# State inputs of a selective scan scaled token-major and turned back by the matrix engine, decays in SBUF, and new engine orders

## The chip, the cores and the metric

The kernel runs on one Trainium2 chip, on all 8 cores. Each core works alone: cores 2b and 2b+1 take batch b of four, the odd one its second half of the tokens with the first half computed again for what is carried over. The metric is device time in microseconds of the slowest core, one launch.

## The reference

The input is 4 x 1024 tokens x 128 channels, float32. Four blocks follow one another, each `x = x + layernorm(f(layernorm(x)))`:

- linear attention with 16 heads of 8, a running sum over the tokens of k times v;
- a mixture of 16 experts (top 2) with a shared one;
- a selective scan with 256 channels and 16 states, which is where the change lies;
- a mixture of 8 experts of 341 hidden units (top 2).

The scan, cut to what matters:

```python
A = -jnp.exp(A_log)                                   # 256 channels x 16 states
delta = jax.nn.softplus(x @ Wd1.T @ Wd2_w.T + Wd2_b)
Bm = x @ WB.T                                         # tokens x 16
Cm = x @ WC.T
def step(h, inp):
    x_l, d_l, B_l, C_l = inp
    h = jnp.exp(d_l[:, :, None] * A) * h + (d_l * x_l)[:, :, None] * B_l[:, None, :]
    return h, jnp.einsum('ben,bn->be', h, C_l)
```

## The kernel before, in words

Tokens go in two groups of 512 (g = 0 the carried half, g = 1 the core's own). In the scan block channels lie on the partitions, in two halves h of 128, and tokens along the free axis. Every engine runs one list of steps written out by hand, `ORDER`, and waits on semaphores only; a step that waits holds up everything behind it on its engine. PSUM has eight banks of 512 float32 columns.

For the carried half only the state at its end is needed (`entry`). Per state n: ScalarE writes the powers exp(A_n x later delta) (`power`, line 997); the sum over tokens of power x B_n x dx is made by VectorE with an accumulating product (`gather`, line 1384). Three forms of the middle product stand beside one another. In `SUMMED` states VectorE first multiplies the row B_n, spread over all partitions by PE, with dx (`weigh_row`, line 1393). In `PRODUCTS` GpSimd multiplies power and dx (line 682) and the gather brings the B row in. In `SPREAD` PE makes dx x B_n at once: dx is turned token-major (`turn_dx`, line 1774), GpSimd makes a diagonal matrix of B_n for each 128 tokens (`diagonal`, line 690), and the product with it turns dx back to channels, scaled (`spread_dx`, line 1788).

For the own half, per state n: PE spreads row B_n into PSUM (`spread_B`, line 1725), ScalarE copies it to SBUF (`copy_B`, 1028), GpSimd multiplies it with dx (`input_product`, 704), ScalarE writes the decay into PSUM (`decay`, 1009), VectorE scans, one instruction for each half (`scan_step`, 1408). Then the state is multiplied with the row C_n, by VectorE (1419) or for five states by GpSimd (715) from a copy (1038), and PE adds the product into `S_SUM` by products with the identity (`add_state`, 1735), with the D term at its start (1732) and the skip product between (1720). `last` and `gate` end the stage on VectorE.

Of the kernel before, what the change touches and what calls it, by code (L numbers as in the profile page):

```python
# [86 lines left out]
def due(count):  # L87
# [10 lines left out]
        ('normalize', 0), ('zT', 0), ('features', 0), ('normalize', 1), ('normalize', 2), ('zT', 1), ('features', 1),  # L98
        ('zT', 2), ('qT', 0), ('normalize', 3), ('normalize', 4), ('split', 0, 0), ('split', 0, 1), ('features', 2),
        ('split', 0, 2), ('qT', 1), ('zT', 3), ('features', 3), ('split', 0, 3), ('qT', 2), ('normalize', 5),  # L100
        ('normalize', 6), ('oT', 0), ('zT', 4), ('zT', 5), ('qT', 3), ('oT', 1), ('normalize', 7), ('features', 4),
        ('features', 5), ('oT', 2), ('oT', 3), ('qT', 4), ('const', 0), ('result', 0), ('zT', 6), ('zT', 7),
        ('features', 6), ('qT', 5), ('qT', 6), ('oT', 4), ('features', 7), ('moe_norm', 0), ('split', 0, 4),
        ('split', 0, 5), ('split', 0, 6), ('prep', 0, 0, 0), ('oT', 5), ('qT', 7), ('const', 1), ('prep', 0, 0, 1),
        ('oT', 6), ('silu', 0, 0, 0), ('silu', 0, 0, 1), ('split', 0, 7), ('split', 0, 8), ('silu', 0, 0, 2),
        ('oT', 7), ('weights', 0, 0), ('silu', 0, 0, 3), ('result', 1), ('silu', 0, 0, 4), ('silu', 0, 0, 5),
        ('silu', 0, 0, 6), ('moe_norm', 1), ('silu', 0, 0, 7), ('prep', 0, 1, 0), ('prep', 0, 1, 1),
        ('silu', 0, 0, 8), ('sum', 0, 0), ('silu', 0, 1, 0), ('weights', 0, 1), ('silu', 0, 1, 1),
        ('moe_result', 0, 0), ('silu', 0, 1, 2), ('silu', 0, 1, 3), ('silu', 0, 1, 4), ('sprep', 0, 0),
        ('sprep', 0, 2), ('silu', 0, 1, 5), ('silu', 0, 1, 6), ('sprep', 0, 3), ('sprep', 0, 4), ('silu', 0, 1, 7),  # L110
        ('silu', 0, 1, 8), ('sprep', 0, 6), ('sprep', 0, 7), ('sprep', 0, 8), ('sum', 0, 1), ('BT',), ('power', 0),
        ('moe_result', 0, 1), ('power', 1), ('power', 2), ('dxT', 0), ('dxT', 1), ('sprep', 1, 0), ('sprep', 1, 2),
        ('power', 3), ('power', 4), ('power', 5), ('power', 6), ('power', 7), ('power', 8), ('sprep', 1, 4),
        ('power', 9), ('power', 10), ('power', 11), ('sprep', 1, 7), ('power', 12), ('split', 1, 0), ('power', 13),
        ('sprep', 1, 6), ('power', 14), ('sprep', 1, 8), ('sprep', 1, 9), ('B', 0), ('power', 15), ('decay', 0),
        ('B', 1), ('B', 2), ('C', 1), ('decay', 1), ('B', 3), ('decay', 2), ('B', 4), ('decay', 3), ('decay', 4),
        ('B', 5), ('split', 1, 1), ('split', 1, 2), ('split', 1, 3), ('split', 1, 4), ('split', 1, 5), ('B', 6),
# [1779 lines left out]
```

## Time and profile before

| | us |
|---|---|
| median of 3 runs | 278.4 |
| the three runs | 267.65, 278.4, 281.71 |
| profiled execution, span of the slowest core (core 2) | 265.2 |
| profiled execution, spans of the other cores | 261.0 to 264.6 |
| the run nearest above the profiled span | 267.65 |
| PE, VectorE, ScalarE, GpSimd busy in the span | 234.7, 205.1, 167.6, 155.8 |

The span runs from the first to the last instruction on a core; a run's time has some microseconds around it. The profile doesn't list the profiled execution's own time beside its span, so it is set to the run nearest above, 2.45 us more. Names in the profile: PE is the matrix engine and PEld its weight loads, DVE is VectorE, ACT ScalarE, POOL GpSimd, SP the queue of transfers.

### The profile page before, as it was taken

How to read it: one execution, taken by the hardware profiler on the slowest of the kernel's cores; microseconds unless marked ns; L12 is line 12 of the kernel's file. 1: busy time of each engine (PE TensorE's matmuls, PEld its weight loads, DVE VectorE, ACT ScalarE, POOL GpSimd, SP SyncE). 2: the span in 40 equal slices, each digit the busy share in tenths (PEclk: the TensorE clock that was granted, in tenths of full speed). 3: DMA queues.
4: the chain of work that ended last, by engine and by line, in shares of the span. 5: the costliest groups of instructions: out<-in, count | busy, mean ns of one | idle time of the engine just before them, and what ended most of it. 6: DMA issues, size and time to landing. Idle time of an engine off the chain costs nothing.

```text
span 265.2 us, 3456 instructions; the slowest of 8 cores (261.0 to 265.2 us)
## 1 busy us (share of the span) xinstructions
PE 234.7 (89%) x912; PEld 140.7 (53%) x912; DVE 205.1 (77%) x458; ACT 167.6 (63%) x362; POOL 155.8 (59%) x155
## 2 busy tenths in 40 slices
PE   6989979989999999889785876778998999999991
PEld 2346646765577544555562433344464765677750
DVE  4548797996988769778889999998977766545654
ACT  3266449655564476889999687665746444757632
POOL 4376658241115002578468999999942003899992
PEclk9999999999999999999997699979999999999997
DMA  4980000000000001600000000000000002333101
GB/s 104 254 235 3 2 2 1 0 2 1 0 0 0 1 2 24 244 2 0 0 0 0 4 1 0 0 0 0 0 2 1 0 1 89 91 90 89 30 0 40
DMA packets 6472, 8.74 MB, mean 33 GB/s; under 512 B 2163, under 2 KB 5043, under 8 KB 6454
## 3 DMA queue, kind: packets, MB, share of 16 engines
q1 hardware_dynamic: 6454, 8.53, 11.2%
q8 instruction: 7, 0.11, 0.2%
q14 instruction: 11, 0.09, 0.1%
HBM read 8.27 MB, written 0.26 MB: 32 GB/s over the span
## 4 chain that ended last, share of the span: by engine, by line
PE 56%; DVE 14%; ACT 12%; issue 8%; POOL 6%; DMA 2%; SPq 1%; POOLq 0%; DVEq 0%; ACTq 0%
PE PS L1626 8%; DVE mh L1408 7%; PE PS L1541 7%; PE PS L1545 6%; PE PS L1542 6%; PE PS L1735 6%; ACT mpow L997 4%; PE PS L1476 4%; POOL routed_parts L732 3%; PE PS L1603 2%; DVE mP L1419 2%; PE PS L1465 2%; ACT L756 2%; POOL akv L651 1%; PE PS L1523 1%
## 5 line engine op out<-in xcount | busy, mean ns | idle before, releaser
L1408 DVE TENSOR_TENSOR_SCAN mh<-PS,entry,mdB 128x512 f32<-128x512 f32 x32 | 38.7, 1265 | 0.8 <-ACT PS L1009 0.8
L704 POOL TENSOR_TENSOR mdB<-mdx,ys 128x1024 f32<-128x1024 f32 x16 | 37.4, 2363 | 2.0 <-DVE mdx L1358 1.4
L1321 DVE TENSOR_TENSOR hidden<-PS,silu 128x512 f32<-128x512 f32 x40 | 26.9, 684 | 14.6 <-ACT silu L886 9.4
L1541 PE MATMUL PS<-z,wsplit 128*128 128x512 f32 x80 | 36.3, 454 | 0.1
L1330 DVE TENSOR_TENSOR hidden<-PS,hidden 128x512 f32<-128x512 f32 x38 | 25.6, 686 | 9.0 <-PE PS L1603 8.6
L1725 PE MATMUL PS<-mparts,pickr 128*128 128x512 f32 x42 | 21.2, 573 | 12.7 <-ACT ys L1028 4.8
L886 ACT ACTIVATE silu<-PS 128x512 f32<-128x512 f32 x40 | 22.9, 591 | 14.7 <-PE PS L1545 14.6
L1542 PE MATMUL PS<-z,wsplit 128*128 128x512 f32 x80 | 31.6, 395 | 0.0
L1545 PE MATMUL PS<-z,wsplit 128*128 128x512 f32 x80 | 31.6, 395 | 0.0
L1735 PE MATMUL PS<-mP,ident 128*128 128x512 f32 x60 | 28.1, 609 | 0.0
L1009 ACT ACTIVATE PS<-mdl,aneg 128x512 f32<-128x512 f32 x32 | 21.9, 690 | 9.7 <-DVE mh L1408 9.7
L725 POOL TENSOR_TENSOR wsplit<-raw,wsplit 128x256 fp32r<-128x256 f32 x31 | 22.4, 734 | 5.9 <-ACT wsplit L833 5.9
L1626 PE MATMUL PS<-hidden,raw 128*128 128x512 f32 x52 | 25.4, 594 | 0.0
L651 POOL TENSOR_TENSOR akv<-aphi,av 128x1024 f32<-128x1024 f32 x8 | 15.6, 1950 | 10.7 <-DVE aphi L1187 10.6
L1465 PE MATMUL PS<-onesb 128*128 128x512 bf16 x65 | 19.1, 448 | 1.6 <-DVE bias L1156 1.6
L1725 PEld LDWEIGHTS PS<-mparts,pickr 128*128 128x128 f32 x42 | 8.3, 207 | 22.6 <-DVE mP L1419 7.0
L1541 PEld LDWEIGHTS PS<-z,wsplit 128*128 128x128 f32 x80 | 15.2, 189 | 7.1 <-issue 3.4
L682 POOL TENSOR_TENSOR mdB<-mpow,mdx 128x1024 f32<-128x1024 f32 x6 | 14.2, 2366 | 7.0 <-ACT mpow L997 5.8
L1735 PEld LDWEIGHTS PS<-mP,ident 128*128 128x128 f32 x60 | 11.9, 198 | 12.1 <-issue 11.3
L732 POOL TENSOR_TENSOR routed_parts<-hidden,routed_parts 128x512 fp32r<-128x512 f32 x14 | 17.8, 1291 | 0.1
L724 POOL TENSOR_TENSOR third_plane<-raw,third_plane 128x128 fp32r<-128x128 f32 x14 | 6.5, 461 | 18.4 <-ACT wsplit L833 18.4
L756 ACT ACT_TABLE_LOAD x13 | 16.7, 1283 | 0.9 <-PEq L1890 0.7
(207 smaller groups left out, 523.2 us busy)
## 6 DMA issues: line engine op xcount, KB each, us to landing
raw<-in_wm SPq DMA_DIRECT2D x10, 576.0 KB, 6.2
wtaps<-in_taps_wide SPq DMA_DIRECT2D x1, 512.0 KB, 4.3
X<-in_x SPq DMA_DIRECT2D x1, 256.0 KB, 5.0
out_x<-X SPq DMA_DIRECT2D x2, 128.0 KB, 1.9
X<-in_x SPq DMA_DIRECT2D x1, 192.0 KB, 3.8
wqkv<-in_wqkv SPq DMA_DIRECT2D x1, 192.0 KB, 2.8
raw<-in_wm SPq DMA_DIRECT2D x1, 192.0 KB, 2.4
wskip<-in_wskip SPq DMA_DIRECT2D x1, 128.0 KB, 5.8
```

What stands on the lines that cost most here:

```text
L704: pool.tensor_tensor(mdB[:, kk % 3], mdx[:, 1], mBs[n % 2].rearrange("p (o t) -> p o t", o=1).to_broadcast([P, 2, GW]), ALU.mult).then_inc ...
L732: pool.tensor_tensor(routed_slot(j, 1), buf["hidden"][:, kth(m, g, k) % HIDDEN, :], routed_slot(j, 0).bitcast(F32), ALU.subtract).then_inc ...
L1321: dve.tensor_tensor(buf["hidden"][:, kk % HIDDEN, :], bank(M_UP[kk % 2]), buf["silu"][:, kk % 2, :], ALU.mult)\
L1330: dve.tensor_tensor(h, bank(M_ROW), h, ALU.mult).then_inc(f["weighted_ready"], 1)
L1408: dve.tensor_tensor_scan(mh[:, n % 3, h, :], bank(S_DEC[h]), mdB[:, kk % 3, h, :], entry[:, h, n:n + 1], ALU.mult, ALU.add).then_inc(MAM[" ...
L1465: mm(bank(k), onesb[:, :], onesb[:, :].rearrange("p (o t) -> p o t", o=1).to_broadcast([P, 4, P]), start=True, stop=True)
L1541: mm(dst, w[0], x[:, 0], start=start, stop=False)
L1542: mm(dst, w[1], x[:, 0], start=False, stop=False)
L1545: return mm(dst, w[0], x[:, 1], start=False, stop=stop)
L1626: mm(bank(M_SUM), raw[:, s, b, 2, :], buf["hidden"][:, kk % HIDDEN, :], start=(k == 0), stop=(k == B - 1)).then_inc(f["block_added"], 1)
L1725: return mm(bank(k), pickr[:, j:j + 1].to_broadcast([P, P]), mparts[:, g, :], start=True, stop=True)
L1735: r = mm(bank(S_SUM[h]), ident[:, :], mP[:, weighed_slot(n), h, :], start=False, stop=(h == 1 and n == ADDED[-2]))
```

## The change

Both halves get their inputs dx x B_n from PE, for all 16 states. dx and B of both groups are turned token-major. There B_n is one number for each partition and tile, so the scaling of a state is either a product of the turned dx with it (1024 columns, by GpSimd, or in four pieces by ScalarE for own states 1, 5, 9, 13) and PE turns that back by eight transposes, or a diagonal matrix (512 columns) and eight products with it, as `spread_dx` did. `DIAGONAL` says which: 13 states of the carried half, 6 of the own. Three slots in SBUF hold what is scaled (`scaled`, in place of `mdB`); the carried half's inputs have two pairs of PSUM banks, the own half's one pair, so input n, half h, waits for scan n-1, half h. Decays lie in SBUF, two of them, and so can be written two states ahead. Powers all lie in a ring of three. B rows, their copies, row products and power products go. GpSimd makes seven output products instead of five, from two copies of C and two slots. Attention's output is turned by an instruction marked as a transpose. All five orders change, those of attention and of the expert blocks too; the weight splits of the last block's first nine pieces are spread over the scan block, and the warm-up products ahead of the carried half go.

```diff
-DECAYS = 3
-SUMMED = (0, 3, 6, 9)
-SPREAD = (2, 5, 8, 11, 13, 15)
-ON_POOL = (1, 4, 7, 10, 13)
+RING = 3
+SCALED_ON_ACT = ((), (1, 5, 9, 13))
+DIAGONAL = ((0, 1, 2, 3, 5, 6, 7, 9, 10, 11, 13, 14, 15), (2, 3, 6, 7, 10, 14))
+ON_POOL = (1, 3, 5, 7, 9, 11, 13)
...
-        S_PREP, S_B, S_C, S_SUM = ((2, 0), (3, 5)), (0, 2), (1, 4), (6, 7)
-        S_SKIP, S_DEC, S_POWER = S_B, S_PREP[1], S_SUM
+        S_PREP, S_C, S_SUM, S_SKIP = ((2, 0), (3, 5)), (1, 4), (6, 7), (0, 2)
+        S_IN = ((S_PREP[0], S_C), (S_PREP[1], S_PREP[1]))
+        S_BT = (S_PREP[0][1], S_SUM[0])
...
+            def scale_input(g, n):                      # GpSimd
+                kk = N * g + n
+                pool.wait_ge(MAM["dxT_copied"], 2 * g + 2)
+                pool.wait_ge(MAM["BT_copied"], g + 1)
+                if due(kk - RING + 1):
+                    pool.wait_ge(MAM["input_turned"], 2 * (kk - RING + 1))
+                if n in DIAGONAL[g]:
+                    r = pool.tensor_tensor(diagonals(g, n), ident[:, :].rearrange("p (o t) -> p o t", o=1)
+                                           .to_broadcast([P, GT, P]),
+                                           BT[:, g, :, n:n + 1].to_broadcast([P, GT, P]), ALU.mult)
                 else:
+                    r = pool.tensor_tensor(scaled_slot(g, n).rearrange("p t h c -> p t (h c)"),
+                                           dxT[:, g].rearrange("p t h c -> p t (h c)"),
+                                           BT[:, g, :, n:n + 1].to_broadcast([P, GT, 2 * P]), ALU.mult)
+                r.then_inc(MAM["pool_scaled"], 1)
...
             def decay(n):
-                    if due(n):
-                        act.wait_ge(MAM["half_scanned"], 2 * (n - 1) + h + 1)
-                    act.activation(bank(S_DEC[h]), mdl[:, 1, h, :], ACT.Exp, scale=aneg[:, h, n:n + 1])
+                    if due(n - 1):
+                        act.wait_ge(MAM["half_scanned"], 2 * (n - 2) + h + 1)
+                    act.activation(mdecay[:, n % 2, h, :], mdl[:, 1, h, :], ACT.Exp, scale=aneg[:, h, n:n + 1])
...
             def gather(n):
                 for h in range(2):
+                    dve.wait_ge(MAM["power_ready"], 2 * n + h + 1)
+                    dve.wait_ge(MAM["input_turned"], 2 * n + h + 1)
+                    power = mpow[:, n % RING, h, :]
+                    dve.scalar_tensor_tensor(power, bank(S_IN[0][n % 2][h]), 1.0, power, ALU.mult, ALU.mult,
                                              accum_out=entry[:, h, n:n + 1]).then_inc(MAM["half_gathered"], 1)
...
             def scan_step(n, *halves):
                 for h in halves:
+                    dve.wait_ge(MAM["input_turned"], 2 * (N + n) + h + 1)
                     dve.wait_ge(MAM["decay_ready"], 2 * n + h + 1)
-                    dve.tensor_tensor_scan(mh[:, n % 3, h, :], bank(S_DEC[h]), mdB[:, kk % 3, h, :],
+                    dve.tensor_tensor_scan(mh[:, n % 3, h, :], mdecay[:, n % 2, h, :], bank(S_IN[1][n % 2][h]),
                                            entry[:, h, n:n + 1], ALU.mult, ALU.add).then_inc(MAM["half_scanned"], 1)
...
             def transpose_output(i):
-                mm(o, ao[:, q, :], ident[:, :], start=(i == 0), stop=True).then_inc(ATT["o_transposed"], 1)
+                mm(o, ao[:, q, :], ident[:, :], start=(i == 0), stop=True, is_transpose=True).then_inc(ATT["o_transposed"], 1)
...
+            def turn_dx(g, u):
+                pe.wait_ge(MAM["delta_ready"], 2 * g + 2)
+                pe.wait_ge(MAM["delta_x_ready"], 2 * g + 2)
...
+            def turn_input(g, n):
+                pe.wait_ge(*input_scaled(g, n))
                 for h in range(2):
+                    if g == 0 and n >= 2:
+                        pe.wait_ge(MAM["half_gathered"], 2 * (n - 2) + h + 1)
+                    elif g == 1 and n >= 1:
+                        pe.wait_ge(MAM["half_scanned"], 2 * (n - 1) + h + 1)
                     for t in range(GT):
+                        to = PS[:, S_IN[g][n % 2][h], t * P:t * P + P]
+                        if n in DIAGONAL[g]:
+                            r = mm(to, dxT[:, g, t, h, :], diagonals(g, n)[:, t], start=True, stop=True)
+                        else:
+                            r = pe.transpose(to, scaled_slot(g, n)[:, t, h, :], ident[:, :])
+                    r.then_inc(MAM["input_turned"], 1)
```

PE's new order from the end of the first expert stage to the end of the scan (`'input', g, n` is a state's input, `sprep` the projections):

```python
('sprep', 0, 7), ('down', 0, 1, 5), ('row', 0, 1, 7), ('BT', 0), ('down', 0, 1, 6), ('dxT', 0, 0), ('dxT', 0, 1),
('down', 0, 1, 7), ('down', 0, 1, 8), ('result', 0, 1), ('input', 0, 0), ('input', 0, 1), ('input', 0, 2),
('input', 0, 3), ('sprep', 1, 1), ('input', 0, 4), ('input', 0, 5), ('sprep', 1, 3), ('sprep', 1, 4),
('input', 0, 6), ('sprep', 1, 5), ('input', 0, 7), ('input', 0, 8), ('sprep', 1, 7), ('input', 0, 9), ('BT', 1),
('input', 0, 10), ('input', 0, 11), ('input', 0, 12), ('dxT', 1, 0), ('input', 0, 13), ('dxT', 1, 1),
('input', 0, 14), ('input', 0, 15), ('input', 1, 0), ('skip',), ('input', 1, 1), ('C', 0), ('C', 1),
('input', 1, 2), ('C', 2), ('add', 0), ('input', 1, 3), ('add', 2), ('C', 3), ('input', 1, 4), ('add', 1),
('C', 4), ('input', 1, 5), ('C', 5), ('input', 1, 6), ('add', 4), ('C', 6), ('input', 1, 7), ('C', 7),
('input', 1, 8), ('add', 3), ('add', 6), ('C', 8), ('C', 9), ('input', 1, 9), ('add', 5), ('input', 1, 10),
('input', 1, 11), ('C', 10), ('C', 11), ('add', 8), ('input', 1, 12), ('add', 7), ('C', 12), ('add', 10),
('C', 13), ('input', 1, 13), ('add', 9), ('C', 14), ('C', 15), ('add', 12), ('input', 1, 14),
('add', 11), ('input', 1, 15), ('add', 14), ('add', 13), ('add', 15)
```

VectorE in that part gathers 0, ends the expert stage (`end, 1, 1, 1`), gathers 1 to 15 with two steps of `sprep` between, and then scans with an output product behind every second state: `scan 0, 1, output 0, scan 2, output 2, scan 3, 4, 5, output 4, scan 6, 7, output 6, scan 8, 9, output 8, scan 10, 11, output 10, scan 12, output 12, scan 13, 14, output 14`, then state 15 in halves.

## Rows read from the trace of the kernel before

**Rows 1.** The page: span, PE's share, the granted clock in 40 slices.
```profile
span 265.2 us, 3456 instructions; the slowest of 8 cores (261.0 to 265.2 us)
PE 234.7 (89%) x912; PEld 140.7 (53%) x912; DVE 205.1 (77%) x458; ACT 167.6 (63%) x362; POOL 155.8 (59%) x155
PEclk9999999999999999999997699979999999999997
```

**Rows 2.** Busy time by stretch: length, then PE, PEld, DVE, ACT, POOL, clock, DMA.
```profile
57.00:103.70 46.70, 46.27 (x173) 27.49 (x171) 37.92 (x100) 25.77 (x49) 8.16 (x10) 1.00 0.00 1
103.70:142.60 38.90, 32.97 (x171) 21.33 (x171) 31.30 (x95) 37.06 (x61) 26.68 (x22) 1.00 0.14 46
142.60:195.50 52.90, 42.21 (x100) 20.16 (x101) 51.54 (x46) 38.00 (x65) 51.57 (x28) 0.90 0.00 1
...
206.20:258.60 52.40, 51.79 (x208) 35.95 (x207) 32.33 (x65) 29.37 (x67) 33.35 (x42) 1.00 0.17 49
```

**Rows 3.** VectorE's timeline in the scan stretch: start, us, line, tiles.
```profile
146.20 7.15 DVE L1408 TENSOR_TENSOR_SCAN mh<-PS,entry,mdB 128x512 f32<-128x512 f32 x6
153.27 2.33 DVE L1419 TENSOR_TENSOR mP<-mh,PS 128x1024 f32<-128x1024 f32 x2
155.51 7.17 DVE L1408 TENSOR_TENSOR_SCAN mh<-PS,entry,mdB 128x512 f32<-128x512 f32 x6
```

**Rows 4.** PE's timeline, the rows that price its kinds of product.
```profile
103.67 0.66 PE L1536 MATMUL PS<-ident,yT 128*128 128x128 f32 x4 [0.34 <-ACT yT L893]
104.16 0.59 PE L1465 MATMUL PS<-onesb 128*128 128x512 bf16 x2
...
109.17 1.04 PE L1774 MATMUL PS<-ident,mdx 128*128 128x128 f32 x8
...
118.47 1.95 PE L1788 MATMUL PS<-diagonals,dxT 128*128 128x128 f32 x16
120.17 0.48 PE L1725 MATMUL PS<-mparts,pickr 128*128 128x512 f32 x1
...
167.63 1.52 PE L1725 MATMUL PS<-mparts,pickr 128*128 128x512 f32 x4
168.99 1.88 PE L1735 MATMUL PS<-mP,ident 128*128 128x512 f32 x4
...
190.93 3.59 PE L1735 MATMUL PS<-mP,ident 128*128 128x512 f32 x8
```

**Rows 5.** Groups of instructions, 103.7 to 142.6: count, busy, mean ns, idle before.
```profile
L682 POOL TENSOR_TENSOR mdB<-mpow,mdx 128x1024 f32<-128x1024 f32 x6 | 14.2, 2366 | 7.0 <-ACT mpow L997 5.8 <-DVE mdB L1384 1.2
...
L690 POOL TENSOR_TENSOR diagonals<-ident,BT 128x512 f32<-128x512 f32 x6 | 6.5, 1101 | 17.6 <-ACT BT L1014 17.6
L756 ACT ACT_TABLE_LOAD x5 | 6.4, 1283 | 0.1
...
L1465 PE MATMUL PS<-onesb 128*128 128x512 bf16 x21 | 4.9, 380 | 0.0
...
L1019 ACT ACTIVATE dxT<-PS 128x512 f32<-128x512 f32 x2 | 1.1, 594 | 0.0
```

**Rows 6.** PE alone in short stretches: length, busy, clock.
```profile
108.00:111.00 3.00, 2.21 (x15) 1.00 0.94 387
143.00:150.00 7.00, 4.62 (x9) 0.51 0.02 4
173.00:178.00 5.00, 4.20 (x8) 0.66 0.00 0
```

**Rows 7.** VectorE's timeline at the end of the first expert stage.
```profile
100.57 2.33 DVE L1365 TENSOR_TENSOR_SCAN mlate<-one,mdl 128x512 f32<-128x512 f32 x2
102.82 1.39 DVE L1355 SCALAR_TENSOR_TENSOR mdx<-mdl,carry,mxs 128x512 f32<-128x512 f32 x2
...
111.33 0.69 DVE L1384 SCALAR_TENSOR_TENSOR mdB<-PS,mdB 128x512 f32<-128x512 f32 x1
```

**Rows 8.** ScalarE's timeline, one decay in the scan stretch.
```profile
152.28 0.69 ACT L1009 ACTIVATE PS<-mdl,aneg 128x512 f32<-128x512 f32 x1 [0.48 <-DVE mh L1408]
```

More of the change, by code:

```diff
@@ L143 @@
-        ('product', 0, 0, 1), ('route', 0, 0, 'others'), ('route', 0, 0, 'largest 1'), ('route', 0, 0, 'equal 1'),
+        ('route', 0, 0, 'ranked 0'), ('route', 0, 0, 'highest 0'), ('route', 0, 0, 'first 0'),
+        ('route', 0, 0, 'others'), ('route', 0, 0, 'largest 1'), ('product', 0, 0, 0), ('route', 0, 0, 'equal 1'),
         ('route', 0, 0, 'ranked 1'), ('route', 0, 0, 'highest 1'), ('route', 0, 0, 'first 1'),
-        ('route', 0, 0, 'both'), ('route', 0, 0, 'weight'), ('route', 0, 0, 'part 0'), ('route', 0, 0, 'rest 0'),
@@ L171 @@
-        ('route', 1, 1, 'others'), ('route', 1, 1, 'largest 1'), ('route', 1, 1, 'equal 1'),
-        ('route', 1, 1, 'ranked 1'), ('route', 1, 1, 'highest 1'), ('route', 1, 1, 'first 1'),
-        ('route', 1, 1, 'both'), ('route', 1, 1, 'chosen'), ('product', 1, 1, 0), ('route', 1, 1, 'total'),
-        ('route', 1, 1, 'inverse'), ('product', 1, 1, 1), ('route', 1, 1, 'weight'), ('route', 1, 1, 'part 0'),
-        ('route', 1, 1, 'rest 0'), ('route', 1, 1, 'part 1'), ('route', 1, 1, 'rest 1'), ('route', 1, 1, 'part 2'),
@@ new lines @@
+        ('route', 0, 1, 'both'), ('route', 0, 1, 'weight'), ('route', 0, 1, 'part 0'), ('route', 0, 1, 'rest 0'),
+        ('route', 0, 1, 'part 1'), ('route', 0, 1, 'rest 1'), ('route', 0, 1, 'part 2'), ('product', 0, 1, 0),
+        ('product', 0, 1, 1), ('end', 1, 0, 0), ('product', 0, 1, 2), ('weigh', 0, 1, 0), ('end', 1, 0, 1),
+        ('product', 0, 1, 3), ('weigh', 0, 1, 1), ('product', 0, 1, 4), ('weigh', 0, 1, 2), ('weigh', 0, 1, 3),
+        ('weigh', 0, 1, 4), ('product', 0, 1, 5), ('sprep', 0, 3), ('product', 0, 1, 6), ('product', 0, 1, 7),
@@ new lines @@
+        ('weigh', 0, 1, 5), ('sprep', 0, 6), ('weigh', 0, 1, 6), ('product', 0, 1, 8), ('sprep', 0, 9),
+        ('weigh', 0, 1, 7), ('suffix',), ('end', 1, 1, 0), ('gather', 0), ('end', 1, 1, 1), ('gather', 1),
+        ('gather', 2), ('gather', 3), ('gather', 4), ('gather', 5), ('gather', 6), ('gather', 7), ('sprep', 1, 6),
+        ('gather', 8), ('gather', 9), ('gather', 10), ('sprep', 1, 9), ('gather', 11), ('gather', 12), ('gather', 13),
+        ('gather', 14), ('gather', 15), ('scan', 0), ('scan', 1), ('output', 0), ('scan', 2), ('output', 2),
@@ new lines @@
+        ('route', 1, 1, 'highest 0'), ('route', 1, 1, 'first 0'), ('route', 1, 1, 'others'),
+        ('route', 1, 1, 'largest 1'), ('route', 1, 1, 'equal 1'), ('route', 1, 1, 'ranked 1'),
+        ('route', 1, 1, 'highest 1'), ('route', 1, 1, 'first 1'), ('route', 1, 1, 'both'), ('product', 1, 1, 0),
+        ('route', 1, 1, 'chosen'), ('route', 1, 1, 'total'), ('route', 1, 1, 'inverse'), ('route', 1, 1, 'weight'),
+        ('route', 1, 1, 'part 0'), ('product', 1, 1, 1), ('route', 1, 1, 'rest 0'), ('route', 1, 1, 'part 1'),
@@ L1721, in skip @@
                        start=True, stop=True).then_inc(MAM["skip_ready"], 1)
-            def row(k, g, j):
-                return mm(bank(k), pickr[:, j:j + 1].to_broadcast([P, P]), mparts[:, g, :], start=True, stop=True)
             def add_state(n):
```

485 lines of the change are left out of this document (205 added, 280 removed), and 16 rows, old and new, of the table ORDER.

## The prediction

> **What bounds the kernel now.** I read the page first: the slowest core spans 265.2 us, PE is busy 89% of it and its granted clock dips only near the middle and at the end [rows 1]. A share over the whole span says little here, so the next view is the table of stretches [rows 2]. It has three kinds. In both expert stages (57.0 to 103.7 and 206.2 to 258.6) PE is busy 46.3 of 46.7 us and 51.8 of 52.4: PE is the bound. In the gather stretch (103.7 to 142.6, from the end of the first expert stage to the first scan of the own half) ScalarE is the bound with 37.1 of 38.9 us, in 32 powers and five table loads. In the scan stretch (142.6 to 195.5) VectorE is busy 51.5 of 52.9 us; the timeline shows six half scans in 7.07 us (1.18 each, the distance of the starts at 146.20 and 153.27) and two output products in 2.24 us (1.12 each) without a hole [rows 3]. GpSimd is busy 51.6 us there, beside VectorE and hardly longer. PE has slack in both: of its 33.0 us in the gather stretch 4.9 are warm-up products [rows 5], and its 42.2 us in the scan stretch are stretched by the clock, 0.51 for seven us and 0.66 for five [rows 6], which today costs nothing.
>
> **The change, part by part.** The change moves work from GpSimd, VectorE and ScalarE to PE, in the two stretches alone. So I sum PE first and ask then what waits remain.
>
> PE's prices, by the distance between starts in the timeline [rows 4]. One state of 256 channels by 512 tokens turned by products with a diagonal: 16 records, 118.47 to 120.17, 1.70 us; others of the six stand at 1.75 to 1.79, I take 1.75. Turned by transposes: eight in 1.04 us with their tail, and four in 0.49 us (103.67 to 104.16), so 0.9. A row of B or C over all partitions: four in 1.36 us (167.63 to 168.99) 0.34 each. The two halves of a state added through the identity: one state 1.88 us with its tail, two 3.59, so 1.71 each.
>
> Removed from PE: ten B rows in the gather stretch, sixteen in the scan stretch, six diagonal products, 19 + 2 warm-ups. Rows: 26 x 0.34 = 8.8 us. Added: 13 diagonal states and 3 transposed ones in the gather stretch, 6 and 10 in the scan stretch, which with the six diagonal ones of before taken off is 13 x 1.75 + 13 x 0.9 = 34.5 us; the second turn of dx (eight transposes, 0.9) and of B (four small products, 0.5). Net +27.1 us. What PE has to do today in the 91.8 us from 103.7 to 195.5 is 33.0 - 4.9 + 42.2 = 70.3 us, less what the half clock stretched: 4.6 busy us at 0.51 and 4.2 at 0.66 would be 2.4 and 2.8 at full clock, 3.6 less [rows 6]. 66.7 + 27.1 = 93.8 us. **PE alone then needs more than the 91.8 us that the two stretches last now**, before it has waited once. It becomes the bound of both.
>
> What goes elsewhere. VectorE loses four row products of 1.2 us and two of its 11 output products (twelve instructions before, the last state in halves): 4.9 and 2.2 us. In the gather stretch this is off the path: it has 31.3 of 38.9 us. GpSimd loses 16 input products of 2.36 us and 6 power products of that size (52 us); it now has 19 diagonals of 1.1 us where it had six (20.9 for 6.5), 9 scalings of 1024 columns, which I price as the input product (21.2), and 7 output products for 5 (16.5 for 11.8) [rows 5]: 58.6 us for 70.3, below PE's load in both stretches. ScalarE loses 16 B copies, gains 4 scalings in four pieces each, two C copies, and a second copy of dx. In the gather stretch its sum rises: three weight splits come in, each half as wide as a dx copy instruction of 0.59, and dx is copied for the second group (1.1), while the first copy goes ahead of the stretch: +1 to +2 us on 37.1 [rows 5]. So there it stays within 2 us of PE and gives no room. The transposed output of attention is marked as a transpose and loses one of its two records, 0.11 us on eight tiles: under 1 us.
>
> Now the waits, walking the new orders with these durations.
> **Start.** dx and B are now turned ahead of the last two down products. VectorE ends dx at 104.2 by the trace because the suffix sums (2.3 us) come first; the new order puts dx first, near 102 [rows 7]. PE, which reaches that place at 101, waits about 1.4 us, then turns 0.9 us, and the last two down products (1.7 us) end two us later than now. For this, scaled inputs are ready at once and the first gather starts near 108 instead of 111.3. Cost of the delay +2 us on all that hangs on x, the conv and the softplus of the own half.
> **Gather stretch.** What stays of today's PE work there is 33.0 - 4.9 - 10.5 (six diagonal states) - 3.4 (ten rows) - 0.9 = 13.3 us, some 12 without the tails counted before each wait; new are 13 x 1.75 + 3 x 0.9 = 25.5 us of inputs and 1.4 for the second turns: 39 us, from about 106. The second turned input waits for gather 1, which stands behind the end of the expert stage on VectorE (2.7 us): PE idles about 1.5 us. Input 15 ends at 146 to 147, ScalarE's last power at 144.6, and the first scan starts at 147.3 where it starts at 142.6: **+4.7 us**.
> **Scan stretch.** PE: the six diagonal and ten transposed inputs 19.5 us less the first, 16 C rows 5.4, additions 26.7, D product and skip 3.6: 54.3 us against 52.9 now. Two things add idle time. Both halves of an input have one bank each, so input n half h waits for scan n-1 half h: that is the loop in which ScalarE's decay stands today, 0.69 us of work ended 0.48 us before the next is let in [rows 8]. A transposed half (0.45) fits in it, a diagonal half (0.88) just. But PE takes its queue in order, and behind each input stand one or two additions of 1.72 us and a C row. While they run, a scan that has ended lets the next input in too late. Between two inputs VectorE offers 1.18 us, or 2.3 with an output product; PE fills 2.06. Walked state by state, with 0.15 us from an end to the start it releases: the first additions can't start until 8 us after input 15 (3 us idle), later holes of 0.3 to 1 us stand where two C rows meet an input or where the output of the same state is waited for; 5.6 us idle in all. From first scan to gate 58.7 us instead of 52.9: **+5.8 us**. GpSimd (42 us of work) and ScalarE (38) come to their places ahead of PE in this walk.
> **Clock.** PE waits between 143 and 150 in both kernels, and the half clock found there could return; today it is covered. One spell of the size of the second one, 5 us at 0.66, costs 5 x 0.34 = 1.7 us; bounds: 0, and both spells, 12 us at about 0.6, 5 us. I take +1.5.
> The trace shows PE at full clock where the eight transposes of dx stand, but after 19 warm-up products [rows 6]. The Trainium skill ("TensorE: Matmul & The Clock Gate", the part on PE-mode transpose) says that transposes don't count as work for the clock; by that rule more of the scan stretch would run at the low level, which is rival 2, and no row here separates the two.
> **Everything else.** The orders of attention and both expert stages are new. The expert stages are full of PE work that doesn't change, so an order can only move their ends: the end now holds about 0.7 us of PE idle. For attention no row here says what another order gives. I take -1.5 us for shorter transposes and better ends, bounds -3 and +3, one in twenty of the stage's 57 us.
>
> Sum: 4.7 + 5.8 + 1.5 - 1.5 = **+10.5 us**, span 275.7. The profiled execution fits the fastest of the three runs, 267.65, which is 2.45 us above its span: there the sum gives 278.2, a factor of 1.039. The median shown is 278.4, 4% above the profiled one, and the same factor on it gives 289. I forecast **289**, and keep 278 inside the range, since single runs lie that far apart.
>
> **Rivals.**
> 1. PE finds its work ready nearly always. Then the stretch costs 93.8 us of PE and about 2.5 us of start and end, 4.5 over today, with -1.5 elsewhere +3: within 2%, 281 on the median. For it: GpSimd and ScalarE run well ahead. Against it: the one bank per half and the order of the queue.
> 2. PE's clock falls in the scan stretch and stays down, since its work there is broken by waits and half its inputs are transposes. 20 us at half clock, four tenths of the stretch and a good deal more than the 12 us of now, cost 10 us more: 299. Against it: PE's busy share rises from 0.8 to 0.9.
> 3. Faster: the short products cost less than the distances of starts say, because weight loads hide better in a longer queue. From 1.1 us per diagonal state (today 1.75) PE's sum falls by 12 us, VectorE and ScalarE bound again, and the two outputs (2.2 us) and the earlier first gather (3) come off, with 3 elsewhere: -8 us, 270. Against it: the 16 records stand without holes in every one of the six, so I find nothing to hide.
> 4. The change doesn't relieve what it aims at: scan and decay take as long with the decay in SBUF and the input in PSUM. The forecast takes that for granted.
>
> **Chances.** Forecast 0.55, rival 1 0.20, rival 2 0.15, rival 3 0.08. Two per cent is about what a measurement of this kernel can tell from no change. Slower by more: 0.72; within: 0.20; faster: 0.08. Range: lower end 274, which is rival 1's 4.5 us with 1.5 of the rest on the lowest run (267.65 + 6), and so takes in the forecast's 278 there; upper end the forecast's 289 with the upper bounds of the clock (3.5 more) and of the rest (4.5 more), less 2 because they seldom meet: 295.
>
> **What would show it.** In the profile after: PE busy above 94% from 104 to 206 and named by most waits of VectorE in the scan stretch (scans behind turned inputs); the first scan at 146 to 149; scan to gate 57 to 60 us; GpSimd below 85% there; 32 inputs at 1.7 and 0.9 us; scans still 1.18. Wrong it would be if the inputs are cheaper, if PE idles more than 10 us in the scan stretch (then a chain through GpSimd or ScalarE binds), or if attention moved by over 3 us.

## The result and the profile after

The changed kernel takes 278.75 us (median of 4 runs, 278.65 to 279.25). Against the kernel before on the same chip the ratio is **1.042 (95% interval 1.041 to 1.044): slower.** In some executions of either kernel two or more cores run for most of the time at a granted clock of about 0.81 and end 10 to 26 us later, as the 278.4 and 281.71 before will have done; they are left out of every ratio and stretch here, so that 267.65 is set beside 278.65, the profiled execution of the changed kernel. A fourth run of the kernel before took 267.46.

The page of the changed kernel, its span, PE's row, the granted clock in 40 slices and the chain that ended last:

```profile
span 276.9 us, 4032 instructions; the slowest of 8 cores (273.9 to 276.9 us)
PE 252.8 (91%) x1181; PEld 165.8 (60%) x1181; DVE 200.6 (72%) x452; ACT 169.2 (61%) x367; POOL 139.3 (50%) x157
PEclk9999999999999999999999999999999999999996
PE 68%; DVE 12%; ACT 5%; POOL 5%; issue 4%; DMA 3%; SPq 2%; DVEq 0%; POOLq 0%; ACTq 0%
```

The dips of the clock in the middle [rows 1] are gone. The stretches, in the columns of [rows 2]; the gather stretch runs from 105.0 to the first scan, the scan stretch from there to the gate:

```profile
57.00:105.00 48.00, 47.34 (x178) 27.70 (x177) 37.66 (x99) 27.99 (x60) 10.43 (x16) 1.00 0.00 1
105.00:148.30 43.30, 40.34 (x284) 33.61 (x285) 28.05 (x88) 39.42 (x68) 25.52 (x28) 1.00 0.12 42
148.30:208.00 59.70, 55.38 (x258) 35.02 (x257) 49.75 (x45) 36.37 (x65) 36.61 (x26) 1.00 0.00 1
```

PE has gone from 33.0 to 40.3 us of work in the gather stretch and from 42.2 to 55.4 in the scan stretch, and GpSimd from 51.6 to 36.6. Landmarks of the two slowest cores, before and after: result transposes 103.7 and 105.1, first scan 142.6 and 148.3, gate 195.5 and 208.0, end 265.2 and 276.9. That is +1.4, +4.3, +6.8 and -0.8 us, in all +11.7. Over all eight cores the stretches are steadier than their places: from result transposes to first scan 38.9 us on five cores before (38.9 to 40.1 on all), 43.1 to 43.2 on six after (42.6 to 43.2); from first scan to gate 51.6 to 52.9 before, **59.6 to 59.7 on all eight after**; from gate to end 69.6 to 70.1 and 68.8 to 69.0. So more is lost in the scan stretch, about 8 us on most cores, than the pair of slowest cores tells.

VectorE's timeline in the scan stretch, where [rows 3] showed none but full rows:

```profile
159.38 2.45 DVE L1374 TENSOR_TENSOR_SCAN mh<-mdecay,entry,PS 128x512 f32<-128x512 f32 x2 [1.47 <-PE PS L1745]
162.66 2.45 DVE L1374 TENSOR_TENSOR_SCAN mh<-mdecay,entry,PS 128x512 f32<-128x512 f32 x2 [0.83 <-ACT mdecay L988]
...
172.42 2.45 DVE L1374 TENSOR_TENSOR_SCAN mh<-mdecay,entry,PS 128x512 f32<-128x512 f32 x2 [1.00 <-ACT mdecay L988]
174.79 1.20 DVE L1385 TENSOR_TENSOR mP<-mh,PS 128x1024 f32<-128x1024 f32 x1
175.90 2.44 DVE L1374 TENSOR_TENSOR_SCAN mh<-mdecay,entry,PS 128x512 f32<-128x512 f32 x2
180.13 2.45 DVE L1374 TENSOR_TENSOR_SCAN mh<-mdecay,entry,PS 128x512 f32<-128x512 f32 x2 [1.78 <-PE PS L1747]
```

The brackets are idle time before the row and who ended it: mostly PE's input products (L1745 diagonal, L1747 turned), some decays of ScalarE, which in their turn wait for a scan to free their slot. The groups of the scan stretch, count, busy, mean ns, idle before:

```profile
L1374 DVE TENSOR_TENSOR_SCAN mh<-mdecay,entry,PS 128x512 f32<-128x512 f32 x32 | 39.0, 1265 | 9.4 <-PE PS L1745 4.2 <-PE PS L1747 3.2 <-ACT mdecay L988 1.8
L1702 PE MATMUL PS<-mP,ident 128*128 128x512 f32 x60 | 28.1, 596 | 0.5 <-DVE mP L1385 0.5
...
L1745 PE MATMUL PS<-scaled,dxT 128*128 128x128 f32 x96 | 12.3, 279 | 1.1 <-DVE mh L1374 1.1
...
L1747 PE MATMUL PS<-ident,scaled 128*128 128x128 f32 x74 | 10.5, 276 | 2.8 <-DVE mh L1374 1.6 <-POOL scaled L695 1.2
...
L695 POOL TENSOR_TENSOR scaled<-dxT,BT 128x1024 f32<-128x1024 f32 x5 | 9.5, 1898 | 0.0
L1759 PE MATMUL PS<-mparts,pickr 128*128 128x512 f32 x16 | 8.9, 598 | 0.0
```

VectorE waits 9.4 us ahead of scans, 7.4 of them for PE. PE itself is idle for 4.3 us only, so it looks like the bound; the experiments ask how much of the 59.7 is PE's work and how much the order in which it has to come.

### The profile page after: what moved, and what is told of

Same layout as the page of the kernel before. It is cut to its first block, busy times and chain, and to the rows that moved or that the text cites. A ratio compares the mean times of both kernels' runs of the same rounds, so it can differ in the third digit from the quotient of the medians.

```text
span 276.9 us, 4032 instructions; the slowest of 8 cores (273.9 to 276.9 us)
## 1 busy us (share of the span) xinstructions
PE 252.8 (91%) x1181; PEld 165.8 (60%) x1181; DVE 200.6 (72%) x452; ACT 169.2 (61%) x367; POOL 139.3 (50%) x157
## 4 chain that ended last, share of the span: by engine, by line
PE 68%; DVE 12%; ACT 5%; POOL 5%; issue 4%; DMA 3%; SPq 2%; DVEq 0%; POOLq 0%; ACTq 0%
PE PS L1745 9%; PE PS L1702 8%; PE PS L1593 7%; PE PS L1508 6%; PE PS L1509 6%; PE PS L1512 6%; DVE mh L1374 4%; DMA X<-in_x 3%; PE PS L1747 3%; PE PS L1443 3%; PE PS L1667 2%; PE PS L1570 2%; POOL routed_parts L724 2%; DVE X L1128 2%; POOL akv L658 1%
## 5 line engine op out<-in xcount | busy, mean ns | idle before, releaser
L1374 DVE TENSOR_TENSOR_SCAN mh<-mdecay,entry,PS 128x512 f32<-128x512 f32 x32 | 39.0, 1265 | 9.4 <-PE PS L1745 4.2
L1745 PEld LDWEIGHTS PS<-scaled,dxT 128*128 128x128 f32 x304 | 35.8, 192 | 8.3 <-issue 6.1
L1745 PE MATMUL PS<-scaled,dxT 128*128 128x128 f32 x304 | 37.4, 277 | 3.6 <-ACT ys L892 1.3
L1508 PE MATMUL PS<-z,wsplit 128*128 128x512 f32 x80 | 38.2, 477 | 0.0
L691 POOL TENSOR_TENSOR scaled<-ident,BT 128x512 f32<-128x512 f32 x19 | 19.7, 1049 | 31.6 <-ACT dxT L998 19.4
L1360 DVE SCALAR_TENSOR_TENSOR mpow<-PS,mpow 128x512 f32<-128x512 f32 x32 | 21.1, 690 | 13.6 <-PE PS L1745 12.9
L988 ACT ACTIVATE mdecay<-mdl,aneg 128x512 f32<-128x512 f32 x32 | 22.1, 718 | 10.1 <-DVE mh L1374 10.0
L707 POOL TENSOR_TENSOR mP<-mh,ys 128x1024 f32<-128x1024 f32 x7 | 16.6, 2366 | 13.7 <-PE PS L1702 7.6
L978 ACT ACTIVATE mpow<-mlate,aneg 128x512 f32<-128x512 f32 x32 | 20.8, 711 | 0.9 <-DVE mpow L1360 0.9
L695 POOL TENSOR_TENSOR scaled<-dxT,BT 128x1024 f32<-128x1024 f32 x9 | 17.1, 1900 | 5.3 <-PE PS L1745 3.1
L1508 PEld LDWEIGHTS PS<-z,wsplit 128*128 128x128 f32 x80 | 15.1, 189 | 6.8 <-issue 3.4
L1509 PEld LDWEIGHTS PS<-z,wsplit 128*128 128x128 f32 x80 | 15.1, 189 | 4.5 <-issue 2.2
```

The costliest lines, as they stand in the source:

```text
L1374: dve.tensor_tensor_scan(mh[:, n % 3, h, :], mdecay[:, n % 2, h, :], bank(S_IN[1][n % 2][h]), entry[:, h, n:n + 1], ALU.mult, ALU.add).the ...
L1508: mm(dst, w[0], x[:, 0], start=start, stop=False)
L1509: mm(dst, w[1], x[:, 0], start=False, stop=False)
L1745: r = mm(to, dxT[:, g, t, h, :], diagonals(g, n)[:, t], start=True, stop=True)
```

## The experiments

The theory: **PE's work sets both stretches (A).** Rivals: the own half's single pair of banks ties PE and VectorE together, so that time is lost in waits and not in work (B), or both (C). Twelve runs follow, the changed kernel once more among them. "Idle" of PE is the stretch's length less PE's busy time.

**No diagonal in the own half.**

```diff
-DIAGONAL = ((0, 1, 2, 3, 5, 6, 7, 9, 10, 11, 13, 14, 15), (2, 3, 6, 7, 10, 14))
+DIAGONAL = ((0, 1, 2, 3, 5, 6, 7, 9, 10, 11, 13, 14, 15), ())
```

> All 16 own-half inputs are turned back by transposes, none by diagonal products. Theory A (PE is the bound of the scan stretch): PE gives up 6 x 0.85 = 5.1 us there, GpSimd takes up the same, so first scan to gate falls from 59.7 us to 54.5 to 56 and the time from 278.7 to about 274.5. Rival B (the single pair of banks is the bound, each input waiting for the scan ahead): under 1.5 us. Rival C (transposes don't hold the clock): the granted clock falls below 0.95 in the scan stretch and the gain is eaten or turned over.

Measured: median 296.46 (6 runs). Core 2, at full clock all through: 58.0 us from first scan to gate for 59.7. Its PE is busy 50.39 us for 55.38. Five us of work taken away give 1.7 us back: PE idles 7.6 us instead of 4.3. By the brackets it waits 4.1 us for scans to free the banks (2.7 in the changed kernel), 1.7 for GpSimd's scaling (1.2) and 1.6 for VectorE's products (0.5). Cores 0, 1, 3, 6 and 7 have a short spell at a lower granted clock in the stretch (mean 0.94 in it on four of them, 0.97 on core 3) and took 59.1 to 61.0, so on most cores the gain is eaten. That is the sign that rival C named. Whether the transposes bring the spell or PE's longer idling does, this run can't tell. A alone is too simple.

**All diagonals in the own half.** `DIAGONAL[1] = tuple(range(N))`.

> All 16 own-half inputs are made by diagonal products. Theory A: PE gets 10 x 0.85 = 8.5 us more in the scan stretch, and since it idles only about 4 us there now, the stretch grows by 7 to 8.5 us, time 286 to 287. Rival B (banks bind, PE has room): 3 us or less more. GpSimd gets 6 us less, so a chain through GpSimd would make it faster.

Measured: median 304.27 (4 runs); cores 0, 1, 4 and 5, at full clock, have 65.5 us from first scan to gate, +5.8 for +8.2 us of PE work (core 0, PE 63.59 busy). PE is then idle for 1.9 us. Upwards the work shows nearly in full, less the idle that it fills; downwards something else catches the gain.

**No diagonal in the carried half, and in neither.** `DIAGONAL = ((), (2, 3, 6, 7, 10, 14))` and `((), ())`.

> All 16 carried-half inputs by transposes. Theory A: PE gives up 13 x 0.85 = 11 us in the gather stretch; ScalarE (39.4 of 43.3 us busy) is late next, so the first scan comes only 3 to 4 us sooner, time about 275. Rival D: GpSimd, which gets 11 us more (25.5 to 36.5 of 43.3) and waits for its three slots, becomes the bound: 0 to 2 us gained or some lost.

> No diagonal products in either half. If the two stretches are bound by PE each by itself, the gains of the two single edits add: about 270 us, ratio to the kernel before 1.01. If PE's transposes let the clock fall, the granted clock shows it here most: below 0.95 from 105 to 205 us.

Measured: 297.05 (6 runs) and 295.65 (6 runs). In the first every core shows 0.81 over the scan stretch, so whether it gains stays open. In the second, cores 2 and 3 don't, and come to 61.0 and 58.1 from first scan to gate, no better than with own diagonals out alone. First gather to first scan takes 39.6 and 40.4 us there (41.0 in the changed kernel), but the first gather comes 3.9 us behind the first of the result transposes, where it came 2.2 us behind it. Both variants show the same start; core 0 of the first, in the columns of [rows 2]:

```profile
104.00:108.00 4.00, 0.76 (x7) 0.79 (x8) 3.51 (x6) 2.50 (x8) 3.67 (x5) 1.00 1.00 289
108.00:112.00 4.00, 1.72 (x11) 1.32 (x9) 3.93 (x12) 3.06 (x6) 2.12 (x2) 0.56 0.09 33
112.00:116.00 4.00, 2.52 (x11) 2.15 (x12) 3.96 (x15) 2.28 (x6) 3.73 (x5) 0.50 0.00 0
```

PE does little from 104 to 108, and then stands at a granted clock of 0.50, the 1.2 GHz level, until about 118. What it waits for isn't a scaled input. GpSimd, VectorE and PE on that core:

```profile
100.22 5.62 POOL L695 TENSOR_TENSOR scaled<-dxT,BT 128x1024 f32<-128x1024 f32 x3 [19.43 <-ACT dxT L998]
...
103.96 1.90 DVE L1118 TENSOR_SCALAR mvn<-mvy 128x4 f32<-128x4 f32 x1
```

```profile
107.24 2.48 PE L1747 MATMUL PS<-ident,scaled 128*128 128x128 f32 x16 [3.85 <-ACT ys L892]
```

A VectorE instruction over four columns, which takes 0.17 us in the changed kernel, takes 1.90 here and ends at 105.86, with GpSimd's third scaling of 1024 columns (105.84). ScalarE's result copy (L892) and the first gather stand behind it, and PE behind ScalarE: 3.85 us of idle time, then 3.36 more for a gather. In the changed kernel GpSimd's first three scalings are diagonals and are done before VectorE comes to that instruction. So the longer scaling delays the start through VectorE, as I read it, by some 1.7 us.

**The changed kernel once more**, as the base of the next three runs.

> The changed kernel once more, unedited, on the chip of these runs, as their base. If the granted clock of 0.81 that four variants showed from some 120 us on belongs to them, all eight cores stand at 0.98 or more here and the median is 278 to 279.5; if it belongs to the chip and to the changed kernel's dense products together, several cores stand below 0.9 and the median is 290 or more. Cores at 0.98 or more: first scan at 145 to 148.5 us, gate 59.6 to 59.7 us later.

Measured: 277.4 (4 runs), all cores at 0.990 to 0.996, ratio to the kernel before 1.034 (1.026 to 1.041); scan stretch 59.6 to 59.7 on every core, and 40.9 to 41.0 us from first gather to first scan on five (40.1 to 41.0 on all), as in the first trace (41.0 on six, 40.4 on two). The result repeats.

**Two pairs of banks for the own half.** Odd states but the last take the banks of the skip product, whose place on PE and ScalarE moves to the end of the stretch.

```diff
-        S_IN = ((S_PREP[0], S_C), (S_PREP[1], S_PREP[1]))
+        S_IN = ((S_PREP[0], S_C), (S_PREP[1], S_PREP[0]))
...
-                    elif g == 1 and n >= 1:
-                        pe.wait_ge(MAM["half_scanned"], 2 * (n - 1) + h + 1)
+                    elif g == 1 and n == 1:
+                        pe.wait_ge(MAM["half_gathered"], 2 * N - 2)
+                    elif g == 1 and n >= 2:
+                        pe.wait_ge(MAM["half_scanned"], 2 * ((n if n < N - 1 else n + 1) - 2) + h + 1)
```

> The own half's inputs take turns in two pairs of banks, so that input n waits for the scan before the last one and not for the last; the skip product moves behind the last inputs to leave a pair free. PE's order is otherwise as it was. Theory A (PE's 55.4 us of work in the stretch set its length, the rest is gaps that move): scan to gate 58.5 to 59.7, ratio to the changed kernel 0.996 to 1. Theory B (the one pair of banks ties PE and VectorE together by halves, and both lose the gaps): 54 to 57.5 us. Theory C (both: freed PE work only shows in part, as the variant without own diagonals said): 57 to 58.5.

Measured: 277.38 median (4 runs, 276.18 to 297.03), and 57.8 to 57.9 us from first scan to gate on all eight cores: -1.8. The time doesn't show it (277.4 without the edit). In the profiled execution the slowest core began its gathers at 107.9, the others at 104.2 to 106.2.

**The same, with each own input one addition earlier in PE's order.**

> The two pairs of banks of the run before, and PE's order uses them: each own input stands one addition earlier, so that a scan finds its input ready. A: PE has the same work, 55.4 us; its gaps of 4.3 us shrink by at most half, 57 to 59 us from scan to gate. B: 54 to 56.5 us. If the inputs' earlier place only delays additions and with them GpSimd's outputs and the decays, 59.7 or more.

Measured: 274.87 (4 runs), 57.5 to 57.6 us. VectorE's last pair of scans starts at 196.66 for 198.51 on core 0, 1.9 us earlier than in the run before, yet the stretch gains only 0.2 to 0.3, since the additions that were put off now end it. Its last rows on core 0:

```profile
196.66 2.45 DVE L1368 TENSOR_TENSOR_SCAN mh<-mdecay,entry,PS 128x512 f32<-128x512 f32 x2 [1.06 <-PE PS L1743]
199.03 1.26 DVE L1379 TENSOR_TENSOR mP<-mh,PS 128x512 f32<-128x512 f32 x2
202.08 0.70 DVE L1385 TENSOR_TENSOR PS<-PS,mP 128x512 f32<-128x512 f32 x1 [1.80 <-PE PS L1696]
```

The last row adds the last half state and waits 1.80 us for PE's additions (L1696). So of the 8 us the single pair of banks costs some 2, not more. B is out as the main cause.

**Additions over half the columns.** Half of the tokens are left out of the sum.

```diff
-                        r = mm(bank(S_SUM[h]), ident[:, :], mP[:, weighed_slot(n), h, :], start=False,
+                        r = mm(PS[:, S_SUM[h], 0:2 * P], ident[:, :], mP[:, weighed_slot(n), h, 0:2 * P], start=False,
```

> The products that add a state's output cover 256 of 512 columns (half of the tokens are left out of the sum), all else as in the changed kernel. This takes 15 states x 2 products x half of about 0.87 us = 13 us from PE in the scan stretch, with no other engine's work, slot or order touched. A (PE's work is the bound): 59.7 us becomes what VectorE needs, its 49.75 us of work and some waits, 51 to 53.5 us. B (one pair of banks couples PE and VectorE, so that PE's surplus is lost in waits): 55 to 58 us. If GpSimd or ScalarE sets the pace instead: over 58 us.

Measured: 270.74 (10 runs, 268.66 to 285.92), ratio to the kernel before 1.007 (1.003 to 1.011); 51.4 us from first scan to gate on four cores, 52.2 on the other four, which have a short spell at a lower clock in the stretch (mean 0.97). Bank layout, order and every other engine are those of the changed kernel; 10.3 us less of PE's work give back 7.5 to 8.3 us, about all that the stretch had lost. The window of the scan stretch on core 0:

```profile
145.20:196.60 51.40, 45.09 (x258) 34.65 (x257) 49.45 (x46) 36.15 (x65) 36.64 (x26) 1.00 0.00 1
```

With PE at 45.1 us VectorE (49.45 of 51.40) is the bound again, as it was before the change. Shorter additions also let a freed bank be filled sooner, so this run by itself doesn't part the amount of PE's work from its place in the queue; the two kernels before it do, where banks and places together gave back 2.1 us. A holds in the scan stretch.

**Inputs ahead, and no own diagonals.** `DIAGONAL[1] = ()` on top of the inputs ahead.

> The kernel with the own inputs in two pairs of banks and one addition earlier, and no diagonal in the own half: its six diagonal inputs are turned instead. PE loses 6 x 0.85 = 5.1 us of its work in the scan stretch, GpSimd gains 6 x 0.85 us, to 41.7 of some 55. PE's work is then some 50.3 us, level with VectorE's 49.7. If PE's surplus was the bound and gaps are no longer coupled: 53 to 55.5 us from first scan to gate (57.6 without this edit), span some 268. If freed work is lost in waits as when the same edit was made with one pair of banks (59.7 to 58.0): 56 to 57.6. If the granted clock falls when fewer products and more transposes run: cores with a mean clock below 0.98, and no gain.

Measured: 273.08 (4 runs), ratio 1.017 (1.009 to 1.024); 54.8 to 54.9 us on six cores. The edit that gave 1.7 us with one pair of banks gives 2.8 of 5.2 with two. PE's idle time goes from 3.9 to 6.3 us. PE's waits, here and in the kernel without the last edit:

```profile
PE PS L1743 <- POOL scaled L689: 3.1, 3, 1.2
PE PS L1755 <- DVE mP L1379: 2.3, 1, 2.3
```

```profile
PE PS L1743 <- POOL scaled L689: 0.3, 1, 0.3
```

The edit that takes 5.2 us from PE gives 5.2 to GpSimd (36.5 to 41.7), since a full scaling takes 1.90 us and a diagonal 1.05, and PE now waits 3.1 us for it where it waited 0.3. That is about what fails to come back. It is read from the brackets; no run makes the scaling cheaper. Cores 3 and 7 took 56.5. Core 3 in its first 12 us, in the columns of [rows 2]:

```profile
145.00:148.00 3.00, 2.17 (x19) 1.70 (x18) 3.00 (x5) 3.00 (x7) 3.00 (x3) 1.00 0.00 0
148.00:151.00 3.00, 0.84 (x6) 0.40 (x4) 3.00 (x3) 2.10 (x4) 1.12 (x1) 1.00 0.00 0
151.00:154.00 3.00, 2.83 (x12) 1.78 (x13) 2.96 (x4) 2.94 (x7) 2.55 (x2) 0.76 0.02 5
154.00:157.00 3.00, 3.00 (x6) 1.28 (x5) 3.00 (x3) 1.02 (x2) 3.00 (x2) 0.67 0.01 3
```

After a hole of 2.2 us in PE's work the clock falls for some 3 us. Core 0 has the same hole (1.01 us busy of those 3) and keeps 1.00. That is the spell the prediction feared; it costs 1.7 us where it comes (56.5 for 54.8).

**Ten diagonals in the carried half instead of thirteen** (6, 10 and 14 out), the own half as changed.

> The changed kernel with ten diagonals in the carried half in place of thirteen: states 6, 10 and 14 are scaled by GpSimd in full and turned. PE loses 3 x 0.85 = 2.6 us in the gather stretch, GpSimd gains as much, to 28 of some 42 us. PE as the bound there: first scan 2 to 2.6 us earlier on each core (142.5 to 145.5), the rest unchanged, ratio to the changed kernel 0.991. If GpSimd's scaled inputs or ScalarE's powers (39.4 us of 43.3) set the pace: within 0.7 us of the changed kernel.

Measured: 277.39 (4 runs). First gather to first scan 39.0 to 39.1 us on seven of eight cores (38.5 on one), for 41.0: -2.0 for 2.5 us less of PE work. Scan stretch 59.7 to 59.8. The time doesn't show it because the slowest core began to gather at 108.4.

**Three of four tiles of each carried input.** `range(GT - 1)` in place of `range(GT)` for the carried half from state 2 on.

> The changed kernel, with the last of four tiles of each carried input from state 2 on not made by PE (what lay in the bank stays, so a quarter of the tokens' inputs is left out). This takes 11 x 0.44 + 3 x 0.22 = 5.5 us from PE in the gather stretch and nothing from any other engine. PE as the bound there: first scan 5 to 5.5 us earlier, at 140 to 142. ScalarE as the bound (39.4 us of work in the stretch's 43.3): 2.5 us earlier at most. VectorE's gathers (28 us) or GpSimd: no later than that either. The scan stretch stays at 59.6 to 59.7.

Measured: 275.88 (4 runs); first gather to first scan again 39.0 us on four cores and 38.3 to 38.7 on four, though PE has 4.5 us less to do (33.7 for 38.2). Neither size of the edit passes 39.0: something else stands there. From result transposes to first scan that is 41.2 us; it was 38.9 before and 43.2 in the changed kernel. So of the 4.3 us lost here only 2.0 are shown to be PE's work. ScalarE's own sum rose by 2.3 us with the change (37.1 to 39.4), which would account for the rest. ScalarE's timeline on core 0:

```profile
129.08 1.28 ACT L748 ACT_TABLE_LOAD   x1
130.37 1.24 ACT L954 ACTIVATE PS<-PS,bd 128x512 f32<-128x512 f32 x2
131.53 1.08 ACT L960 ACTIVATE mdl<-PS 128x512 f32<-128x512 f32 x2
132.63 1.28 ACT L748 ACT_TABLE_LOAD   x1
133.92 3.79 ACT L978 ACTIVATE mpow<-mlate,aneg 128x512 f32<-128x512 f32 x6
137.62 0.57 ACT L998 ACTIVATE dxT<-PS 128x512 f32<-128x512 f32 x1
138.09 1.33 ACT L978 ACTIVATE mpow<-mlate,aneg 128x512 f32<-128x512 f32 x2
139.32 0.58 ACT L998 ACTIVATE dxT<-PS 128x512 f32<-128x512 f32 x1
139.80 0.21 ACT L993 ACTIVATE BT<-PS 128x64 f32<-128x64 f32 x1
139.90 1.33 ACT L978 ACTIVATE mpow<-mlate,aneg 128x512 f32<-128x512 f32 x2
141.12 0.41 ACT L824 ACTIVATE wsplit<-raw 128x256 fp32r<-128x256 f32 x1
141.43 1.33 ACT L988 ACTIVATE mdecay<-mdl,aneg 128x512 f32<-128x512 f32 x2
```

It has no hole for 13.7 us, and behind its copies GpSimd scales the first own input (140.14, 1.90 us, after waiting 2.66 for BT), which PE turns for the first scan at 142.96; the first decay ends at 142.76 too. With ten diagonals ScalarE is busy 37.2 of 40 us and PE 36.7 (104 to 144). I read ScalarE as the next bound; no run takes work from it.

**All of it**: two pairs of banks, inputs ahead, own half without diagonals, ten in the carried.

> Both edits together: two pairs of banks with inputs earlier, no diagonal in the own half, ten in the carried. PE as the bound of both stretches: the gains add, some 4 us in the scan stretch and 2.3 in the gather stretch, span 265 to 267, own time 267 to 270, level with the kernel before. If ScalarE holds the gather stretch: 268 to 270 of span. If the clock falls: more.

Measured: 271.70 (5 runs, 270.70 to 272.42), ratio to the kernel before **1.010 (1.006 to 1.015)**. 54.8 us of scan stretch on two cores, 56.5 to 56.6 on the six with the short clock spell; 39.0 us from first gather to first scan, or less. The gains of the stretches add. The time was expected at 267 to 270 if the clock held; six cores lost 1.7 us to the spell. No version here beats the kernel before.

The scan stretch in one table, from the windows of one core at full clock each:

| kernel | PE busy | VectorE busy | length | PE idle |
|---|---|---|---|---|
| own all diagonal | 63.6 | 49.9 | 65.5 | 1.9 |
| changed | 55.4 | 49.8 | 59.7 | 4.3 |
| two pairs of banks | 53.8 | 49.5 | 57.8 | 4.0 |
| inputs ahead | 53.7 | 49.5 | 57.6 | 3.9 |
| own turned | 50.4 | 49.8 | 58.0 | 7.6 |
| inputs ahead, own turned | 48.5 | 49.4 | 54.8 | 6.3 |
| additions halved | 45.1 | 49.5 | 51.4 | 6.3 |

Busy time isn't work to the last us: with two pairs of banks PE has the products of the changed kernel and is busy 1.6 us less, as its rows are shorter on average (a C row 0.57 us for 0.60).

## Why the prediction held, point by point

**The bound.** PE's sum over both stretches (93.8 us, more than the 91.8 they lasted) was the step on which the rest stood. Measured: 40.34 + 55.38 = 95.7 us. The direction follows from it, and the halved additions show it by experiment for the scan stretch; in the gather stretch fewer diagonals show it for 2.0 of the 4.3 us lost. The size needs PE's waits too: the two stretches took 103.0 us, 7.3 of them idle. In the profiled execution's terms 278.2 was expected and 278.65 came; the factor was 1.039, the ratio 1.042. That it came so close is in part luck: the stretches came out 2.0 us longer and the rest cost 0.7 more, against 1.5 us of clock that didn't come and a distance from span to time of 1.75 us for 2.45. The 289 of the forecast is the factor on the median of 278.4, though the profile answers to 267.65; it lies 10 us above the time, and this choice of base, not the mechanism, is the miss.

**Start.** The last down products were to end 2 us later and the first gather to come near 108. The result transposes came 1.4 us later (105.1), the first gather at 107.3. PE waited for dx not at all (dx done on VectorE at 100.77, PE's turn at 101.67), where 1.4 us of wait were forecast: VectorE's new order puts it earlier than the walk had it.

**Gather stretch.** First scan at 147.3 was forecast and 148.3 came, +5.7 on the slowest core against +4.7. PE's larger holes are 1.32 us before the second input, for a result of the expert stage on ScalarE, and 1.22 before the fourth, for a gather (1.5 were forecast, for the latter alone); PE was busy 93% of this stretch and of the next, under the 94% named. ScalarE was to stay within 2 us of PE and did, 39.4 for 40.3. What the forecast had no term for is that something else, ScalarE by my reading, takes over when the stretch is 2 us shorter.

**Scan stretch: the term that was mis-sized.** +5.8 us was forecast, and +6.8 came on that pair of cores, 8 on most. The walk gave PE 54.3 us of work and 5.6 idle; it has 55.4 and 4.3. The two terms of the walk add up to 59.9, not to the 58.7 that it took as its result, and 59.7 came: most of the miss is in that sum. The base hid a part too: 52.9 us is the longest of the eight cores before, most had 51.7. VectorE's holes go with turned inputs as expected, but 1.8 us of them with decays, which the walk had on time. One row names GpSimd, the last here, with the row of VectorE that answers to it:

```profile
183.61 1.28 DVE L1374 TENSOR_TENSOR_SCAN mh<-mdecay,entry,PS 128x512 f32<-128x512 f32 x1
```

```profile
181.91 1.95 PE L1745 MATMUL PS<-scaled,dxT 128*128 128x128 f32 x16
185.03 0.63 PE L1747 MATMUL PS<-ident,scaled 128*128 128x128 f32 x4 [1.17 <-POOL scaled L695]
```

The turned input waits 1.17 us, by the bracket for GpSimd's scaling. That scaling ends at 184.93. But the first half of the scan ahead of the input ends at 184.89, and with one pair of banks the input may not start sooner; with two pairs and the same order no wait of PE for GpSimd is left in the stretch. I read that hole as both: neither alone would shorten it. GpSimd, at 61%, was ahead, as the walk had it.

**Clock.** +1.5 was forecast and 0 came: the granted clock is 1.00 through both stretches. The two errors nearly cancel, +7.3 for scan stretch and clock together against 6.8. The short spell does exist and costs 1.7 us, the size of the forecast's 5 us at 0.66, but in other variants than this one.

The Trainium skill ("TensorE: Matmul & The Clock Gate", the part on PE-mode transpose) holds that transposes don't count as work for the clock, which was rival 2. Rival 2's 20 us at half clock came in no scan stretch read here. With every own input turned, core 0 of the inputs-ahead variant keeps 1.00 from first scan to gate. But short spells come with that edit: on two of eight cores with the inputs ahead, on six of eight in the last variant, on none in the changed kernel. They come too on four of eight cores with halved additions, where the inputs are those of the changed kernel. PE idles 6 us or more in each of these, and 4.3 us or less in the kernels without a spell; no run parts the idling from the transposes. Where turned inputs stood almost alone and PE had waited before (108 to 116 in the variant with no carried diagonals) it was 0.50 to 0.56. So the rule itself stays open.

**Everything else.** -1.5 forecast; -0.8 from gate to end came, where the clock dips in the last slice alone, before and after. What the new attention order gave isn't parted from the +1.4 at the result transposes.

**The rivals.** 1, PE kept fed (281 on the same base): its 4.5 us of start, gather and scan stretch stand against 12.5 measured; idle time that it left out was 3.0 + 4.3 us, and PE's work came out 1.9 us longer. 3, cheaper short products: eight transposes take 1.03 us with their tail and 16 records with a diagonal 1.95, as before [rows 4]. 4: four scans in a row take 4.77 us by the distance of starts, 1.19 each for 1.18 [rows 3], and a decay 0.72 busy for 0.69 [rows 8]; the new places of the operands cost nothing.

## What to carry to other kernels

Before work is moved from one engine to another, sum each engine by stretch after the move and compare it with the stretch's present length: here one column of prices showed that the change could not win, though not by how much it would lose. An fp32 product with the identity or a diagonal isn't free for being on an engine that has slack; where 42 of 53 us are taken and the mover adds 13, it becomes the bound. And once engines that feed each other are near level, freed work returns only in part (1.7 and 2.8 of 5 us here, 2.0 of 4.5 in the gather stretch); to price an edit there, ask which engine is next, by how little, and whether the edit gives that engine more to do.

## What the runs showed of the hardware

- GpSimd's product of 128 x 1024 with one number for each partition and tile, spread over the columns, takes 1.90 us, while the one with two full operands takes 2.37 (L707 in the same trace). The forecast had priced both alike; it was off the path.
- A VectorE instruction can be held up by GpSimd inside its own row, where no bracket shows a wait: TENSOR_SCALAR over 128x4 took 1.90 us on all eight cores of both variants without carried diagonals, and on the core shown it ends with a GpSimd product of 128x1024 (105.86 and 105.84). It took 0.17 us in the changed kernel, where GpSimd's scalings were done before it. That GpSimd holds it is my reading of the two ends.
